# Two-attention transformer on one core: masking fused into the row minimum, projections one to a unit, slot inversion in whole chunks

### What is the reference?

```python
def _L0_xattn_ref(query, key, value, mask, Wq, bq, Wk, bk, Wv, bv, Wo, bo):   # 16 heads of 16
    Q = (query @ Wq.T + bq).reshape(b, s, NUM_HEADS, D_K).transpose(0, 2, 1, 3)
    K = (key @ Wk.T + bk).reshape(b, s, NUM_HEADS, D_K).transpose(0, 2, 1, 3)
    V = (value @ Wv.T + bv).reshape(b, s, NUM_HEADS, D_K).transpose(0, 2, 1, 3)
    scores = jnp.einsum('bhqd,bhkd->bhqk', Q, K) / jnp.sqrt(jnp.float32(D_K))
    scores = jnp.where(mask == 0, -jnp.inf, scores)
    attn = jax.nn.softmax(scores, axis=-1)
    x = jnp.einsum('bhqk,bhkd->bhqd', attn, V)
    x = x.transpose(0, 2, 1, 3).reshape(b, s, D_MODEL)
    return x @ Wo.T + bo
...
def _L1_ffn_ref(x, router_w, router_b, W1, b1, W2, b2):
    logits = jnp.einsum('bsd,de->bse', x, router_w) + router_b
    topk_scores, topk_idx = jax.lax.top_k(logits, TOP_K)
    topk_gates = jax.nn.softmax(topk_scores, axis=-1)
...
x = x + _L0_xattn_ref(_layernorm(x, axis=-1), ctx_1024, ctx_1024, mask_1x1xSxS2_ik0, ...)
x = x + _L0_ffn_ref(_layernorm(x, axis=-1), ...)
x = x + _L1_xattn_ref(_layernorm(x, axis=-1), ctx_1024, ctx_1024, ...)
x = x + _L1_ffn_ref(_layernorm(x, axis=-1), ...)
```

### What does the change do?

In `attend_keys` the mask products are gone: VectorE adds a float32 mask to the scores and takes the row minimum in one fused operation per 128 x 256 tile (four a unit), writing the masked scores to SBUF, where ScalarE reads them. The scores then have one PSUM buffer a unit instead of two, and one of the banks so freed is a second bank for the steps. Each unit begins with the scores of the unit two ahead, and then has at most one step. The output bias is added to x by GpSimd ahead of time; VectorE adds the projection to x in place, and the row statistics follow in units 1 and 2 of the next batch but one, with the copy of mean and variance on GpSimd.

In `route` a chunk holds eight groups instead of four; three whole-chunk VectorE operations and one on GpSimd take the place of 24 small VectorE ones for the same eight groups.

```diff
-        mask_b = sb("mask_b", [P, QT, S], BF16)
-        ident_b = sb("ident_b", [P, P], BF16)
+        mask_f = sb("mask_f", [P, QT, S])
+        masked = sb("masked", [P, 2, 2, QT, S])
...
-        ps_step = ctx.enter_context(nc.psum_tensor("a_ps_step", [P, 512], F32))
+        ps_step = [ctx.enter_context(nc.psum_tensor(f"a_ps_step{i}", [P, 512], F32)) for i in range(2)]
         ps_o = ctx.enter_context(nc.psum_tensor("a_ps_o", [P, 512], F32))
-        ps_s = ctx.enter_context(nc.psum_tensor("a_ps_s", [P, 2, 2, QT, S], F32))
+        ps_s = ctx.enter_context(nc.psum_tensor("a_ps_s", [P, 2, QT, S], F32))
         ps_t = ctx.enter_context(nc.psum_tensor("a_ps_t", [P, 2, QT, S], F32))
-        step4 = ps_step[:, :].rearrange("p (a b) -> p a b", a=2)
+        step4 = [ps[:, :].rearrange("p (a b) -> p a b", a=2) for ps in ps_step]
...
             body(0, 0, True, False, True)
-            with eng.Fori(1, B - 4, 2) as b:
-                body(b, 1, False, False, True)
-                body(b + 1, 0, False, False, True)
-            body(B - 3, 1, False, False, True)
+            body(1, 1, False, False, True)
+            with eng.Fori(2, B - 3, 2) as b:
+                body(b, 0, False, False, True)
+                body(b + 1, 1, False, False, True)
             body(B - 2, 0, False, False, False)
             body(B - 1, 1, False, True, False)
...
             def numerators(b, u, par):
                 n = b * U + u
                 for i in range(2):
                     act.wait_ge(nmx_ready, 2 * n + i + 1)
                     for t in range(QT):
-                        last = act.activation(pr[:, par, QT * i + t, :], ps_s[:, par, i, t, :], ACT.Exp,
+                        last = act.activation(pr[:, par, QT * i + t, :], masked[:, par, i, t, :], ACT.Exp,
                                               bias=nmx[:, par, QT * i + t:QT * i + t + 1], scale=-1.0)
                     last.then_inc(pr_ready, 1)

...
             def body(b, par, first, last, ahead):
                 for u in range(U):
-                    if u == 0 and ahead:
-                        step_xnT(b + 2)
                     if not (last and u == U - 1):
                         numerators(b, u + 1, (u + 1) % 2)
                     if u == 0 and ahead:
+                        step_xnT(b + 2)
+                    if u == 1 and ahead:
                         step_q(b + 2)
-                    if u == 1 and ahead:
+                    if u == 2 and ahead:
...
+                pool.tensor_tensor(kit.x[:, rows, :], kit.x[:, rows, :], added[:, :, :], ALU.add).then_inc(x_biased, 1)
...
+            def keep_mean_var(b, par):
+
+                pool.wait_ge(aggr_ready, b + 1)
+                pool.tensor_copy(kit.mv[:, bass.ds(QT * b, QT), :], aggr[:, par, :, :]).then_inc(mv_kept, 1)
...
-            def minima(b, u, par):
+            def minima(b, u, par, behind=()):

                 n = b * U + u
+                for signal, count in behind:
+                    dve.wait_ge(signal, count)
                 if not isinstance(b, int) or n >= 2:
                     dve.wait_ge(pr_ready, 2 * (n - 1))
                 for i in range(2):
-                    rows = slice(QT * i, QT * (i + 1))
                     dve.wait_ge(s_ps, 2 * n + i + 1)
-                    dve.tensor_reduce(nmx[:, par, rows], ps_s[:, par, i, :, :], AX.X, ALU.min).then_inc(nmx_ready, 1)
+                    dve.sem_inc(scores_seen, 1)
+                    for t in range(QT):
+                        last = dve.tensor_tensor_reduce(out=masked[:, par, i, t, :], in0=ps_s[:, i, t, :], in1=mask_f[:, t, :],
+                                                        scale=1.0, scalar=3e38, op0=ALU.add, op1=ALU.min,
+                                                        accum_out=nmx[:, par, QT * i + t:QT * i + t + 1])
+                    last.then_inc(nmx_ready, 1)
...
             def step_y(b):
                 dve.wait_ge(y_ps, b + 1)
-                dve.tensor_tensor(upd[:, :, :], step4, added[:, :, :], ALU.add).then_inc(upd_ready, 1)
-                dve.wait_ge(upd_ready, b + 2)
+                dve.wait_ge(x_biased, b + 1)
+                rows = bass.ds(QT * b, QT)
+                dve.tensor_tensor(kit.x[:, rows, :], kit.x[:, rows, :], step4[1], ALU.add).then_inc(x_ready, 1)
+
+            def take_stats(b):
+
+                for t in range(QT):
+                    last = dve.bn_stats(stats[:, t, :], kit.x[:, bass.ds(QT * b + t, 1), :].rearrange("p t c -> p (t c)"))
+                last.then_inc(stats_ready, 1)
+
+            def aggregate(b, par):
+
+                for t in range(QT):
+                    last = dve.bn_aggr(aggr[:, par, t, :], stats[:, t, :])
+                last.then_inc(aggr_ready, 1)
...
             def body(b, par, first, last, ahead):
+                kept = not isinstance(b, int) or b >= 2
                 for u in range(U):
-                    dve.wait_ge(t_ps, 2 * (b * U + u) + 1)
-                    dve.tensor_copy(prT[:, u % 4, 0, :, :], ps_t[:, 0, :, :]).then_inc(prT_dve, 1)
+                    if not (last and u >= U - 2):
+                        behind = ()
+                        if kept and u == 1:
+                            behind = (x_ready, b - 1),
+                        if kept and u == 2:
+                            behind = (stats_ready, b - 1), (mv_kept, b - 1)
+                        minima(b, u + 2, u % 2, behind)
+                    if kept and u == 1:
+                        take_stats(b - 2)
+                    if kept and u == 2:
+                        aggregate(b - 2, par)
                     if u == 3 and not last:
                         step_v(b + 1, 1 - par)
                     if u == 4 and not first:
@@ -511,14 +548,12 @@
                         step_back(b - 1, 1)
                     if u == 7 and not first:
                         step_y(b - 1)
-                    if not (last and u >= U - 2):
-                        minima(b, u + 2, u % 2)
+                    dve.wait_ge(t_ps, 2 * (b * U + u) + 1)
+                    dve.tensor_copy(prT[:, u % 4, 0, :, :], ps_t[:, 0, :, :]).then_inc(prT_dve, 1)
                     if u % 2 == 0 and not (first and u == 0):

                         dve.wait_ge(o_ps, b * (H // G) + u // 2)
                         take_group((u // 2 - 1) % (H // G), 1 - par if u == 0 else par)
-                    if u == 7 and not first:
-                        keep_rows(dve, kit, bass.ds(QT * (b - 1), QT), upd, xnew, stats, aggr, x_ready, b - 1)
...
             batches(dve, body)
             dve.wait_ge(o_ps, B * H // G)
             take_group(H // G - 1, 1)
+            dve.wait_ge(x_ready, B - 1)
+            take_stats(B - 2)
             step_back(B - 1, 0)
+            dve.wait_ge(stats_ready, B - 1)
+            dve.wait_ge(mv_kept, B - 1)
+            aggregate(B - 2, 0)
             step_back(B - 1, 1)
             step_y(B - 1)
-            keep_rows(dve, kit, bass.ds(QT * (B - 1), QT), upd, xnew, stats, aggr, x_ready, B - 1)
+            dve.wait_ge(x_ready, B)
+            take_stats(B - 1)
+            dve.wait_ge(stats_ready, B)
+            dve.wait_ge(mv_kept, B)
+            aggregate(B - 1, 1)
...
+                n = b * U + u
+                if not isinstance(b, int) or n >= 1:
+                    pe.wait_ge(nmx_ready, 2 * n + i - 1)
                 for t in range(QT):
-                    last = pe.matmul(ps_s[:, u % 2, i, t, :], q.stacked[:, par, 2 * u + i, P * t:P * (t + 1)],
-                                     k.stacked[:, par, 2 * u + i, :], start=False, stop=t == QT - 1)
+                    last = pe.matmul(ps_s[:, i, t, :], q.stacked[:, par, 2 * u + i, P * t:P * (t + 1)],
+                                     k.stacked[:, par, 2 * u + i, :], start=True, stop=True)
                 last.then_inc(s_ps, 1)
...
             def body(b, par, first, last, ahead):
                 for u in range(U):
+                    for i in range(2):
+                        if u < U - 2:
+                            scores(b, u + 2, par, i)
+                        elif not last:
+                            scores(b + 1, u + 2 - U, 1 - par, i)
                     if u == 0 and ahead:
                         if first:
                             pe.wait_ge(k.taken, 2)
-                        else:
-                            pe.wait_ge(upd_ready, b)
-                            pe.wait_ge(v_ready, b + 1)
                         step_xnT(b + 2)
                     if u == 1 and ahead:
-                        step_k(b + 2, par, (q.taken, b + 3))
+                        step_q(b + 2, (q.taken, 2) if first else (v_ready, 2) if isinstance(b, int) and b == 1 else (x_ready, b - 1))
+                    if u == 2 and ahead:
...
                     if u == 3 and not last:
-                        step_v(b + 1, 1 - par, (k.taken, b + 3) if ahead else (upd_ready, b))
...
                     if u == 4 and not first:
```

(103 more changed lines are left out.)

46 lines of the change are left out of this document (22 added, 24 removed).

### Where does the old version spend its time?

One profiled execution on the slowest core, in us unless ns is written; L12 is line 12 of the kernel. 1 busy time (PEld: TensorE's weight loads), 2 busy tenths in 40 slices (PEclk: granted clock), 3 DMA queues, 4 the chain that ended last, 5 costly groups with the idle time before them and its releaser, 6 DMA issues. The chain is left out here.

```text
span 1748.8 us, 37776 instructions
## 1 busy us (share of the span) xinstructions
PE 1476.1 (84%) x13155; PEld 1210.5 (69%) x13246; DVE 1226.3 (70%) x2335; ACT 887.7 (51%) x1879; POOL 1048.0 (60%) x785
## 2 busy tenths in 40 slices
PE   3799999999977865888887877684699999999996
PEld 2577677777656654565565655383599999999996
DVE  3477877777866871988988889649655556565653
ACT  1566666666643324655555554220155556555553
POOL 3776766667414530766766667500377777777774
PEclk9899999999988996999999999856799999999998
DMA  6646565555500014343443434094377777777784
GB/s 211 169 134 193 158 173 159 167 173 153 155 25 30 0 34 108 95 109 100 109 112 98 107 98 103 20 358 153 99 209 212 216 211 212 221 202 222 204 222 113
DMA packets 113211, 255.58 MB, mean 146 GB/s; under 512 B 12480, under 2 KB 72128, under 8 KB 106880
## 3 DMA queue, kind: packets, MB, share of 16 engines
q1 hardware_dynamic: 72432, 151.31, 29.5%
q0 software_dynamic: 37440, 102.26, 21.6%
q10 hardware_dynamic: 3280, 1.25, 0.3%
HBM read 193.70 MB, written 61.08 MB: 146 GB/s over the span
## 5 line engine op out<-in xcount | busy, mean ns | idle before, releaser
L1113 POOL TENSOR_TENSOR c_pr<-c_ex,c_rden 128x1024 f32<-128x1024 f32 x128 | 254.2, 1988 | 158.2 <-DVE c_rden L1166 146.0
L1940 PE MATMUL e_ps_y<-e_w_high,e_hT 128*128 128x256 f32 x1248 | 231.7, 285 | 10.7 <-DMA e_w_low<-weights_low,low_at 10.5
L1924 PE MATMUL e_ps_h<-e_rowsT,e_w_high 128*128 128x256 f32 x1248 | 239.1, 284 | 1.6 <-DMA e_w_low<-weights_low,low_at 1.6
L336 ACT ACTIVATE a_pr<-a_ps_s,a_nmx 128x256 f32<-128x256 f32 x512 | 202.6, 493 | 57.0 <-DVE a_nmx L475 56.8
L1757 ACT ACTIVATE e_h<-e_ps_h,e_b_now 128x256 f32<-128x256 f32 x312 | 129.6, 466 | 168.8 <-PE e_ps_h L1924 152.5
L1147 DVE TENSOR_REDUCE c_mxb<-c_ps_s 128x64 bf16<-128x1024 f32 x128 | 152.3, 1191 | 75.9 <-PE c_ps_s L1267 72.7
L1924 PEld LDWEIGHTS e_ps_h<-e_rowsT,e_w_high 128*128 128x128 f32 x1248 | 201.3, 193 | 2.0 <-issue 2.0
L1940 PEld LDWEIGHTS e_ps_y<-e_w_high,e_hT 128*128 128x128 f32 x1248 | 191.0, 189 | 14.6 <-issue 14.1
L1815 POOL DMA_INDIRECT e_w_low<-weights_low,low_at x156 | 163.1, 1046 | 61.6 <-issue 36.6
L1027 ACT ACTIVATE c_ex<-c_ps_s 128x1024 f32<-128x1024 f32 x128 | 131.6, 1028 | 120.6 <-PE c_ps_s L1276 120.5
L1861 DVE TENSOR_TENSOR e_hT<-e_h,e_hT 128x512 fp32r<-128x512 f32 x156 | 108.3, 695 | 111.9 <-ACT e_hT L1765 111.1
(11 more groups left out here) (222 smaller groups left out, 3327.7 us busy)
## 6 DMA issues: line engine op xcount, KB each, us to landing
a_w_whole<-in_w SPq DMA_DIRECT2D x16, 1024.0 KB, 7.4
weights_low<-a_w_low SPq DMA_DIRECT2D x16, 1024.0 KB, 5.5
w<-in_w SPq DMA_DIRECT2D x8, 2048.0 KB, 22.6
k_parts<-a_k_parts SPq DMA_DIRECT2D x16, 384.0 KB, 2.6
q_parts<-a_q_parts SPq DMA_DIRECT2D x16, 384.0 KB, 4.6
a_k_stacked<-k_parts SPq DMA_DIRECT2D x16, 384.0 KB
a_q_stacked<-q_parts SPq DMA_DIRECT2D x16, 384.0 KB, 4.7
k_parts<-c_k_parts SPq DMA_DIRECT2D x16, 384.0 KB, 3.4
```

Of the source, the lines that this page charges most:

```text
L336: last = act.activation(pr[:, par, QT * i + t, :], ps_s[:, par, i, t, :], ACT.Exp, bias=nmx[:, par, QT * i + t:QT * i + t + 1], scale=-1.0)
L1113: pool.tensor_tensor(pr[:, i, :, qs].rearrange("p h q -> p q h"), ex[:, i % 2, qs, :], rden[:, (2 * i + u) % DENS, :].unsqueeze(2).to_broa ...
L1924: last = pe.matmul(ps_h[:, f, :], w1_pair((w_high, w_low)[a], p)[:, c, P * (f % 2):P * (f % 2 + 1)], rowsT[b][:, c, :], start=c == 0 and ( ...
L1940: last = pe.matmul(ps_y[:, t, :], hT[a][:, p % 2, i, P * t:P * (t + 1)], w2_pair((w_high, w_low)[b], p)[:, i, :], start=p == 0 and t == 0 ...
```

### How fast was the old version?

| | |
|---|---|
| median of 3 runs | 1752.55 us (1750.56 to 1755.87) |
| profiled execution | 1750.59 us, span 1748.8 us |
| first attention | from the start to about 510 us |
| slot inversion | about 1199 to 1243 us |
| busy over the span | PE 84%, VectorE (DVE) 70%, ScalarE (ACT) 51%, GpSimd (POOL) 60% |

### What did the forecast say?

The prediction took TensorE to bound the first attention, with VectorE close behind; 41 us there plus 17 us in the slot inversion made 58 us faster, so 1695 us, range 1672 to 1735.

### Did it help?

New time over old: 0.9755, so faster.

The changed kernel takes 1710.07 us (1705.35 to 1710.87) against 1751.55 us (1748.72 to 1755.87): ratio 0.9755, 95% interval 0.9728 to 0.9783, about 42 us faster (41 by the medians, 43 by the ratio). The profiled execution took 1709.37 us, its span is 1707.5 us.

What follows compares the result with a forecast made beforehand.

Steps and rivals of the forecast that it cites:

- allowance for VectorE: First attention: VectorE's 2.8 us a unit, uneven, and scores with one PSUM buffer, so 3.25 us instead of 3.13.
- TensorE sets the pace: First attention: TensorE, busy 58.6 of 60 us, is the bound; without mask products a unit falls 0.44 to 3.13 us.
- The unit time: First attention: a unit was expected to take 3.25 us after the change, against 3.57 us before.
- The attention's gain: First attention, 128 units: a gain of about 41 us from the expected unit of 3.25 us.
- The fused operation: First attention, VectorE: four a unit, priced like the 256-element product with PSUM at 0.425 us, 1.70 us together.
- The way to slower: First attention: fused operation takes 0.75 us, unit 4.1, stage loses about 64 us, kernel about 1800 us; slower chance 0.09.
- The slot inversion: Routing: 44.2 us falls to 23, perhaps 27 beside GpSimd, at 2.8 us a chunk for 8 chunks; gain about 17 us.

### Why the prediction came out inside its range, and where it was wrong

The kernel was forecast at 1695 us, 58 us faster, of which 41 in the first attention and 17 in the slot inversion. It measured 1710.07 us, 42 us faster: 30 in the attention and 13 in the inversion by the run of the changed kernel with the old inversion (ratio 0.9831 against 0.9755). That the time lies inside the forecast's range is in part luck: 3.25 us a unit, 26.0 a batch, was reached by an allowance for VectorE, and the batch stopped at 26.4 us for another reason.

**The main cause.** The first attention got faster because two bounds of nearly equal length were taken away together, TensorE's mask products and VectorE's row update in one burst. In the kernel before, leaving out the mask products alone gave 6 us, spreading the row update alone 12 us, both together 38 us (ratios 0.9964, 0.9932, 0.9782). The batch fell from 28.6 us to 26.4, and there a third bound stopped it: GpSimd's 21.3 us of work a batch plus its 5.1 us wait for the expert weights, a ring through one buffer. A second buffer gave another 28 us (ratio 0.9593) and brought the batch to about 24.5 us. The new order of the units has a share too: with the mask products put back, the changed kernel lost only 10 us (ratio 0.9814) and kept a batch of 26.4 to 26.8 us, 2 us less than TensorE needed for the same products in the old order. How much of it is the order, the second step bank or the fused operation stays open.

**TensorE sets the pace: only half right.** The prediction read this from 58.6 busy us of 60 and priced the mask products at 0.22 us each, 56 us in all as long as TensorE stays the bound. It didn't stay so: with nothing but them left out of the kernel before, TensorE was busy 53.2 of 60 us, the batch was as long as before, and 6 us were gained. This is the step that failed. VectorE's 45.6 us of 60 looked like slack, but VectorE does the row update in one piece, and the minima come behind it. That piece was 3.3 us long in the kernel before and 5.5 without the mask products, where its row addition began 2.1 us before the end of GpSimd's weight split instead of 1.0. So the second bound grew as the first went; that GpSimd's work is what stretched it is read from the timelines, not isolated. The Trainium skill ("Trainium Kernel Development and Optimization", Performance Expectations) warns that matmul busy time is a bad metric for distance from the roofline, since matmuls are pipelined, and names MFU (the arithmetic done as a share of the engine's peak) and the busy share of the weight loads as the good ones. The traces agree: with the mask products put back into the changed kernel, matmul busy time was 58.6 of 60 us as in the kernel before, while a batch took 26.4 to 26.8 us instead of 28.6 and weight loads rose from 43.5 to 45.7. With two weight buffers a batch took 24.5 us instead of 28.6, and weight loads rose from 43.5 to 46.4 us of 60, while matmul busy time only went from 58.6 to 59.1.

**The unit time: right in size, wrong in cause.** 3.25 us a unit were forecast, from uneven work and one score buffer; 26.4 / 8 = 3.30 us were measured. The score buffer cost little: TensorE waited 0.3 us in 300 for the minima. What held it was the wait for the stacked k parts, 23.2 us in 300, behind GpSimd's ring. GpSimd was never summed for the new pace, though its 41.5 us of 60 and its wait for the load could be read beforehand.

**The attention's gain: 30 instead of 41.** The prediction took 0.32 us from all 128 units. In the middle a batch gained 2.2 us, which over 16 batches would be 35, but from the first to the last copy of turned rows the stage took 416.9 us instead of 446.3, 29 less. And the first units start later: the first copy begins at 64.3 us instead of 60.7, and at 64.2 to 67.6 in the four other runs that have the new order of the first steps, but at 60.1 to 61.7 in the four that have the old one. The later start is about 4 of the 8 us by which the attention gained less than the kernel before did with the spread row update and no mask products (30 against 38 us, intervals overlapping).

**The fused operation: right.** It was priced by a neighbour at 0.425 us and took 0.420, with 0.083 for a read of the accumulator behind it. The way to slower needed 0.75.

**The slot inversion: 13 instead of 17.** A chunk was priced at 2.8 us, and at about 3.4 beside GpSimd; it takes 3.6, and the excess over 2.8 is one operation's. The token product takes 1.83 us for 624 elements beside GpSimd's product; the comparison before it takes 0.81. In the kernel before, two inputs from SBUF without GpSimd took 0.424 us for 256. By the Trainium skill ("SBUF — State Buffer", SBUF: two separate sides) a VectorE operation with two SBUF inputs and a GpSimd operation that reads SBUF exclude each other through a shared port pair. The trace agrees: the product ended 0.66 us after GpSimd's, and the old row addition, 2.69 us in one batch of the kernel before without mask products, ended 0.55 us after GpSimd's split. Having VectorE do both products was not tried.

### What carries over to other kernels?

Price a removal by what the next bound allows: list every engine's work a batch and every ring through a single buffer, the idle helper's included, before multiplying a saving by the count. A nearly full engine can stand beside another bound of the same length; look at bursts in one batch's timeline, not at means, and expect that a removal shifts what runs beside what: a burst of 3.3 us became 5.5. And a transfer isn't early because it is issued early: at another place among the transfers the same load took 18.3 us instead of 7.4, while a second buffer with the same place in the queue gave 28 us.

### What was not expected of the hardware?

A 1 MB load asked for sooner, ahead of about 9 us of GpSimd's work instead of behind it, left GpSimd waiting no less: it took 18.3 us in the median against 7.4. The fused add and minimum appears as two instructions, 420 ns and a read of the accumulator of 83 ns, but four of them start 0.35 us apart, closer than the length of one.
